# Two chained cross-attentions on eight cores: first keys and mix with plain waits, and new engine orders

## The chip, the cores and the metric

The kernel runs on all 8 cores of one Trainium2 chip, two dies of four cores. The cores don't exchange anything: cores 2b and 2b+1 compute batch b, each one every second row of x. The metric is the device time in microseconds of the slowest core. Verdicts faster and slower begin at 2%.

## The reference

```python
# x: (4, 1024, 256), ctx: (4, 154, 256), all float32
def layer0(left, right, Wq, Wk, Wv):                 # one head of 256
    q, k, v = left @ Wq, right @ Wk, right @ Wv
    attn = softmax(q @ k.T * 256 ** -0.5)
    return attn @ v + left

def layer1(Q, K, V, W_Q, W_K, W_V, W_O, gamma, beta):    # 16 heads of 64
    scores = heads(Q @ W_Q) @ heads(K @ W_K).T / 8 + causal_mask
    out = concat(softmax(scores) @ heads(V @ W_V)) @ W_O
    x = Q + out
    return layernorm(x, eps=1e-5) * gamma + beta

y = layer0(x, ctx, Wq, Wk, Wv)
result = layer1(y, ctx, ctx, W_Q, W_K, W_V, W_O, gamma, beta)
```

## The kernel before

Each core holds 512 rows of x, transposed, in four row tiles of 128, and all 154 rows of the context.

Layer 0. `keys0` is the product of Wk and the context, `mix` the product of Wq and `keys0`, so that `scores0 t` of row tile t is one product of x and `mix`. A softmax follows (`max0`, `exp0`, `inverse0`, `norm0`), a transposition (`turn0`) and the product with the values (`values0_main` for the first 128 rows of the context, `values0_tail` for the last 26, then `y 0` and `y 1`, one for each half of the features). `y_add` adds x.

Layer 1. The heads go in 4 groups of 4. A step s (16 of them) is one group on one row tile, and `scores s pair` are two of its heads. `queries p` and `keys g` make the inputs, `turn s` transposes the probabilities, `attend p` multiplies with the values for two heads, `attend_tail` does the same for the last 26 rows of the context, `project p t` adds a pair's share of the output of row tile t into a bank, `keep t` adds y there. The last two attends are cut in halves (`attend_half p half`: row tiles 0 and 1, or 2 and 3). The layer norm of tiles 0 and 1 goes first, then tile 2, then tile 3 (`moments`, `centre`, `deviation`, `rstd`, `result` 0 to 2).

Precision. Most products are made of three fp32r passes, high times high, high times low and low times high. So a matrix is copied twice: a rounded copy (names in `_hi`: `wq_hi c`, `wv_hi c`, `wo_hi c` for a quarter of a weight, `queries_hi`, `keys_hi`, `turn0_hi`, ...), and what the rounding left (`_lo`). Plain fp32 products show as two instructions each.

The order of work. Each engine has its list in `ORDERS`, written out, and takes its items strictly in that order; semaphores join the lists. `PLACES` gives each product one of eight PSUM banks, and before PE writes a bank it waits until the user before it has been emptied (`free_bank`, `emptied`). A rounded copy of a weight can stand in the list of ACT, DVE or POOL. Such a copy first waits for its load (`wq_in`, `wv_in`, `wo_in`), and what is behind it in the same list waits too. The loads are issued by SP one after the other: head (Wk and context), wq0, x0, x1, wv0, then 512 KB blocks wk0, wq0_cols (tile wq_raw, rounded as `wq_hi 0` and `1`), wk1, wv0_cols, wv1_cols, wq1_cols (`wq_hi 2` and `3`), the mask, wo0 (tile wo_raw, `wo_hi 0` and `1`), wo1, and gamma and beta.

The start. PE multiplies a block of zeros until the first load is there (`warm`: 8 products, 16 instructions, L989). `keys0` follows (L976), one half into each of two banks; ACT copies half 0 out, DVE half 1 (L700). In `mix_first` (L1008) PE waits for half 0 alone, makes the two products with it, then waits for half 1. `scores_first` (L1035) does the same with the two halves of `mix`. Between them `stay_warm` multiplies zeros again (2 products, 4 instructions of 64 columns, L994).

In the trace some tiles share memory and carry another's name: the weights wk and wv lie in pt_main, the rounded wv in cT, the transposed probabilities of layer 0 in q_last.

Of the kernel before, what the change touches and what calls it, by code (L numbers as in the profile page):

```python
# [13 lines left out]
H, DK = 16, 64  # L14
# [16 lines left out]
WARM = 8  # L31
FILL = 2
# [16 lines left out]
    ("warm",): "scores0", ("attend", 0): "scores1", ("attend", 1): "job1", ("attend", 2): "job0",  # L49
    ("attend", 3): "scores1", ("attend", 4): "job1", ("attend", 5): "turned_tail",  # L50
    ("attend_half", 6, 0): "turned_main", ("attend_half", 6, 1): "scores0", ("attend_half", 7, 0): "turned_tail",
    ("attend_half", 7, 1): "turned_main", ("keys", 0): "job0", ("keys", 1): "scores0", ("keys", 2): "turned_tail",
    ("keys", 3): "turned_main", ("queries", 0): "scores1", ("queries", 1): "job0", ("queries", 2): "job1",
    ("queries", 3): "scores1", ("queries", 4): "acc0", ("queries", 5): "scores0", ("queries", 6): "job0",
    ("queries", 7): "job1", ("scores", 0, 0): "turned_main", ("scores", 0, 1): "scores0",
    ("scores", 1, 0): "scores1", ("scores", 1, 1): "acc1", ("scores", 10, 0): "turned_tail",
    ("scores", 10, 1): "acc1", ("scores", 11, 0): "scores0", ("scores", 11, 1): "turned_main",
    ("scores", 12, 0): "acc1", ("scores", 12, 1): "job0", ("scores", 13, 0): "job1",
    ("scores", 13, 1): "turned_main", ("scores", 14, 0): "scores0", ("scores", 14, 1): "scores1",
    ("scores", 15, 0): "job0", ("scores", 15, 1): "scores1", ("scores", 2, 0): "turned_tail",  # L60
    ("scores", 2, 1): "job0", ("scores", 3, 0): "scores0", ("scores", 3, 1): "acc0",
    ("scores", 4, 0): "turned_tail", ("scores", 4, 1): "turned_main", ("scores", 5, 0): "scores1",
    ("scores", 5, 1): "job1", ("scores", 6, 0): "turned_main", ("scores", 6, 1): "acc1",
    ("scores", 7, 0): "turned_tail", ("scores", 7, 1): "job0", ("scores", 8, 0): "turned_main",
    ("scores", 8, 1): "scores0", ("scores", 9, 0): "turned_tail", ("scores", 9, 1): "scores1",
    ("scores0", 0): "scores0", ("scores0", 1): "job1", ("scores0", 2): "job0", ("scores0", 3): "acc1",
    ("tail", 0): "job0", ("tail", 1): "acc1", ("tail", 2): "turned_tail", ("tail", 3): "job1",
    ("tail_last",): "job1", ("turn", 0): "scores0", ("turn", 1): "turned_tail", ("turn", 10): "scores0",
    ("turn", 11): "scores1", ("turn", 12): "turned_main", ("turn", 13): "scores0", ("turn", 14): "job0",
    ("turn", 15): "scores1", ("turn", 2): "scores0", ("turn", 3): "acc1", ("turn", 4): "turned_tail",  # L70
    ("turn", 5): "acc0", ("turn", 6): "scores0", ("turn", 7): "turned_main", ("turn", 8): "job1",
    ("turn", 9): "scores0", ("turn0_main",): "scores1", ("turn0_tail",): "job1", ("values", 0): "turned_main",
    ("values", 1): "turned_tail", ("values0_main",): "turned_tail", ("values0_tail",): "acc0",
    ("values_tail",): "acc1", ("y", 0): "job1", ("y", 1): "scores1",
# [11 lines left out]
        attend_tail 0, scores 7 0, scores 7 1, attend_tail 1, attend 0, attend 1, scores 8 0, turn 4,
        scores 8 1, queries 6, scores 9 0, turn 5, scores 9 1, turn 6, keep 0, keep 1, project 0 1, turn 7,
        project 1 0, scores 10 0, project 0 0, queries 7, attend_tail 2, scores 10 1, scores 11 0,
        attend_tail 3, scores 11 1, attend 2, attend 3, scores 12 0, turn 8, scores 12 1, turn 9,
        scores 13 0, scores 13 1, project 3 1, turn 10, project 3 0, turn 11, project 2 0, project 1 1,  # L90
        keep 2, scores 14 0, scores 14 1, scores 15 0, project 2 1, project 2 2, attend_tail 4,
        attend_tail 5, attend 4, attend 5, project 1 2, turn 12, scores 15 1, turn 13, project 5 0,
        project 5 2, project 4 0, project 4 1, attend_half_tail 6 0, attend_half_tail 7 0, project 5 1,
        attend_half 6 0, attend_half 7 0, turn 14, project 0 2, project 4 2, turn 15, project 6 1,
        project 3 2, project 7 1, project 6 0, attend_half_tail 6 1, project 7 0, attend_half_tail 7 1,
# [1226 lines left out]
```

## Time and profile before

| what | us |
|---|---|
| time before, median of 2 runs | 87.7 (87.62 to 87.78) |
| the profiled execution | 87.64 |
| its span, first to last instruction, slowest core (7) | 85.8 |
| spans of the eight cores | 84.8 to 85.8 |
| PE busy in the span (core 7) | 79.6, 93% |
| DVE, ACT, POOL busy | 65.4, 62.8, 56.1 |

The time of the execution is 1.84 us more than the span of its slowest core. A span is counted on each core from its own first instruction. PE busy counts matmuls with their modelled ends, so that a stretch of PE can show as full and still hold short waits.

### The profile page before, as it was taken

Reading aid. Unit: us, or ns where it says so; the run is one execution under the profiler, and the core shown is the slowest. Engines: PE = TensorE matmul, PEld = TensorE weight load, DVE = VectorE, ACT = ScalarE, POOL = GpSimd, SP = SyncE. Lnnn points to the kernel's source line nnn. Section 1 sums busy time; section 2 is a strip of 40 time slices with the busy share of each in tenths; the row PEclk is TensorE's granted clock in tenths of the full one; section 3 lists DMA queues with packets and bytes.
Section 4 is the critical chain, followed back from the end, with each engine's and each line's share of the span. In section 5 each row is a group of like instructions: output and inputs, shape, how many; then the busy total and the mean of one; then the engine's idle time right before and its main releaser. Section 6 shows DMA issues by size and latency. Waiting matters only on the chain.

```text
span 85.8 us, 1727 instructions; the slowest of 8 cores (84.8 to 85.8 us)
## 1 busy us (share of the span) xinstructions
PE 79.6 (93%) x548; PEld 66.6 (78%) x548; DVE 65.4 (76%) x157; ACT 62.8 (73%) x212; POOL 56.1 (65%) x78
## 2 busy tenths in 40 slices
PE   5999899799999999999999999999999999999910
PEld 5998659595899788898729998849995696997900
DVE  1011749979899999999998998899995593369990
ACT  6011458936599999999999999998796987944110
POOL 4999001987993999999969899588468339400000
PEclk9999999999999999999999999999999999999999
DMA  1999999999300000000000000000000000000311
GB/s 26 285 172 286 315 302 342 269 312 361 138 0 8 0 0 0 0 8 0 0 4 0 0 8 0 0 0 0 4 0 0 0 8 0 0 0 0 118 65 61
DMA packets 2744, 6.63 MB, mean 77 GB/s; under 512 B 304, under 2 KB 944, under 8 KB 2736
## 3 DMA queue, kind: packets, MB, share of 16 engines
q1 hardware_dynamic: 2736, 6.54, 25.0%
q8 instruction: 4, 0.07, 0.3%
q14 instruction: 4, 0.03, 0.1%
HBM read 6.01 MB, written 0.52 MB: 76 GB/s over the span
## 4 chain that ended last, share of the span: by engine, by line
PE 75%; DVE 10%; DMA 9%; issue 2%; SPq 1%; ACT 1%
PE acc L952 10%; DMA x_halves<-packed_dram 9%; PE job L964 5%; PE scores L1150 4%; PE job L1185 3%; PE scores L964 3%; PE job L969 2%; PE turned_main L952 2%; PE scores L1185 2%; PE turned_tail L952 2%; DVE x_halves L867 2%; DVE yT L882 2%; DVE stats L856 2%; PE scores L969 2%; PE scores L1141 1%
## 5 line engine op out<-in xcount | busy, mean ns | idle before, releaser
L407 POOL TENSOR_TENSOR probs<-exps,inv_sums 128x512 f32<-128x512 f32 (+1 forms) x32 | 21.7, 698 | 7.4 <-DVE inv_sums L813 7.4
L413 POOL TENSOR_TENSOR wq_lo<-wq_raw,wq_hi 128x512 fp32r<-128x512 f32 x4 | 5.1, 1290 | 6.3 <-DVE wq_hi L751 6.3
L590 ACT ACTIVATE exps<-scores,neg_max 128x154 f32<-128x154 f32 x20 | 7.8, 411 | 0.9 <-DVE neg_max L807 0.8
L952 PE MATMUL acc<-wo_hi,cT_hi 128*128 128x256 f32 x24 | 7.6, 315 | 0.0
L952 PE MATMUL acc<-wo_hi,cT_lo 128*128 128x256 f32 x24 | 6.7, 280 | 0.0
L952 PE MATMUL acc<-wo_lo,cT_hi 128*128 128x256 f32 x24 | 6.7, 280 | 0.0
L413 POOL TENSOR_TENSOR wo_lo<-wo_raw,wo_hi 128x512 fp32r<-128x512 f32 x4 | 5.1, 1283 | 1.1 <-DVE wo_hi L756 1.1
L413 POOL TENSOR_TENSOR cT_lo<-pt_main,cT_hi 128x512 fp32r<-128x512 f32 x4 | 5.6, 1395 | 0.1
L952 PEld LDWEIGHTS acc<-wo_hi,cT_hi 128*128 128x128 f32 x24 | 4.5, 189 | 0.8 <-issue 0.8
L1150 PE MATMUL scores<-ident,probs 128*128 128x128 f32 x32 | 4.9, 275 | 0.0
L989 PE MATMUL scores<-yT 128*128 128x128 f32 x16 | 3.8, 431 | 1.1 <-DVE yT L885 1.1
L807 DVE TENSOR_REDUCE neg_max<-scores 128x2 f32<-128x308 f32 x10 | 4.6, 472 | 0.2
L590 ACT ACTIVATE exps<-turned_main,neg_max 128x154 f32<-128x154 f32 x12 | 4.7, 421 | 0.0
L590 ACT ACTIVATE exps<-job,neg_max 128x154 f32<-128x154 f32 x12 | 4.6, 398 | 0.1
L952 PEld LDWEIGHTS acc<-wo_lo,cT_hi 128*128 128x128 f32 x24 | 4.6, 190 | 0.0
L590 ACT ACTIVATION_READ_ACCUMULATOR exps<-scores,neg_max 128x1 f32 x20 | 4.5, 227 | 0.0
L952 PEld LDWEIGHTS acc<-wo_hi,cT_lo 128*128 128x128 f32 x24 | 4.5, 188 | 0.0
L989 PEld LDWEIGHTS scores<-yT 128*128 128x128 f32 x16 | 3.5, 330 | 1.1 <-DVE yT L885 1.1
L700 DVE TENSOR_SCALAR keys<-turned_main 128x154 f32<-128x154 f32 x1 | 0.3, 319 | 4.9 <-PE turned_main L976 4.9
L696 DVE TENSOR_TENSOR pt_tail<-job,pt_tail 64x256 fp32r<-64x256 f32 (+2 forms) x7 | 3.7, 535 | 0.2
L590 ACT ACTIVATE exps<-turned_tail,neg_max 128x154 f32<-128x154 f32 x10 | 3.9, 403 | 0.1
L590 ACT ACTIVATE exps<-acc,neg_max 128x154 f32<-128x154 f32 x10 | 3.9, 410 | 0.0
(315 smaller groups left out, 297.6 us busy)
## 6 DMA issues: line engine op xcount, KB each, us to landing
pt_main<-packed_dram SPq DMA_DIRECT2D x4, 512.0 KB, 11.5
wq_raw<-packed_dram SPq DMA_DIRECT2D x2, 512.0 KB, 11.3
wo_raw<-packed_dram SPq DMA_DIRECT2D x2, 512.0 KB, 14.1
x_halves<-packed_dram SPq DMA_DIRECT2D x2, 256.0 KB, 6.7
out_dram<-yT SPq DMA_DIRECT2D x4, 128.0 KB, 1.8
head<-packed_dram SPq DMA_DIRECT2D x1, 416.0 KB, 3.5
wq_s<-packed_dram SPq DMA_DIRECT2D x1, 256.0 KB, 4.2
wv_s<-packed_dram SPq DMA_DIRECT2D x1, 256.0 KB, 7.4
```

The source lines that it names most:

```text
L407: last = pool.tensor_tensor(dst, exps[:, s % RING, :, first:first + width], inv_sums[:, t, :].unsqueeze(2).broadcast_to([P, HG, width]), A ...
L413: return pool.tensor_tensor(dst, whole, hi.bitcast(F32), ALU.subtract)
L590: last = act.activation(exps[:, s % RING, h, :], bank_of("scores", s, pair)[:, a * J:(a + 1) * J], ACT.Exp, bias=neg_max[:, t, h:h + 1], a ...
L696: return dve.tensor_tensor(dst, whole, hi.bitcast(F32), ALU.subtract)
L807: dve.tensor_reduce(neg_max[:, t, 2 * pair:2 * pair + 2], two, AX.X, ALU.max, negate=True)\
L856: dve.bn_stats(stats[:, t, :], sums_of(t)).then_inc(stats_ready, 1)
L952: last = pe.matmul(dst, a, b, start=start and k == 0 and m == 0, stop=stop and k == n - 1 and m == 2, skip_group_check=not (start and stop))
L964: pe.matmul(dst, left[k][m], right[k][0], start=k == 0 and m == 0, stop=False, skip_group_check=not stop)
L969: last = pe.matmul(dst, left[k][0], right[k][1], start=False, stop=stop and k == n - 1, skip_group_check=not stop)
L989: pe.matmul(bank_of("warm")[:, 0:P], zeros, zeros, start=True, stop=True)
L1150: last = pe.transpose(bank_of("turn", s)[:, h * P:(h + 1) * P], probs[:, s % RING, h * JM:(h + 1) * JM], ident[:, :])
L1185: last = pe.matmul(rows[a * DK:(a + 1) * DK, :], v_main[:, (HG * g + h) * DK:(HG * g + h + 1) * DK], pt_main[:, g % 2, h, :], start=False, ...
```

## The change

`keys0` and `mix` are waited for as wholes: PE starts `mix` only when both halves of `keys0` are copied, and the first `scores0` when both halves of `mix` are. `stay_warm` is gone, and `warm` makes 7 products instead of 8. All four lists and all places are new. The computation is the same. What moves, as far as it is spoken of below:

- PE: `keys 1` stands behind `y 0` and `y 1`; `keys 0` writes bank acc0, whose user before it is `values0_tail`; `keep 3` stands ahead of the last halves; `scores 15 1` ahead of `turn 12`.
- DVE: `wq_hi 1` ahead of `values0_lo` and `turn0_lo`, `wq_hi 0` no longer there; three more `turned_out`, among them those of steps 13 to 15; `max 15 1` ahead of `attend_lo 5`.
- ACT: `wq_hi 0` ahead of `turn0_hi`, then `wv_hi 1`; `wq_hi 2` and `wo_hi 0` between `queries_hi 0` and `queries_hi 1`; `wo_hi 2` at step 8; `keys_twice` of groups 1 and 2 (before: 1 and 3); three fewer `turned_out`, `wv_hi 2` gone; the table for the square root behind `attend_half_hi 7 0`.
- POOL: three rounded copies fewer; `ctx_lo` first; `norm 15` ahead of `wo_lo 3`.

```diff
-WARM = 8
-FILL = 2
+WARM = 7
...
-    ("attend_half", 7, 1): "turned_main", ("keys", 0): "job0", ("keys", 1): "scores0", ("keys", 2): "turned_tail",
...
+    ("attend_half", 7, 1): "job1", ("keys", 0): "acc0", ("keys", 1): "job0", ("keys", 2): "acc1",
...
     "tensor": """
         warm, keys0, mix, scores0 0, scores0 1, scores0 2, values0_main, scores0 3, turn0 0, values0_tail,
-        turn0 1, turn0 2, turn0 3, keys 0, keys 1, y 0, y 1, keys 2, queries 0, queries 1, scores 0 0,
...
+        turn0 1, turn0 2, turn0 3, keys 0, y 0, y 1, keys 1, keys 2, queries 0, queries 1, scores 0 0,
+        queries 2, scores 0 1, scores 1 0, scores 1 1, scores 2 0, queries 3, scores 2 1, scores 3 0,
...
     "scalar": """
-        keys0_out, mix_out, exp0 0, exp0 1, exp0 2, exp0 3, ctx_hi, values0_hi, turn0_hi, keys_hi 0,
-        keys_hi 1, y_hi 0, y_hi 1, keys_hi 2, queries_hi 0, queries_hi 1, keys_twice 1, wv_hi 2,
...
+        keys0_out, mix_out, exp0 0, exp0 1, exp0 2, exp0 3, values0_hi, ctx_hi, wq_hi 0, turn0_hi, wv_hi 1,
+        keys_hi 0, y_hi 0, y_hi 1, keys_hi 1, keys_hi 2, queries_hi 0, wq_hi 2, wo_hi 0, queries_hi 1,
+        keys_twice 1, queries_hi 2, exp 0 0, exp 0 1, exp 1 0, queries_hi 3, exp 1 1, exp 2 0, exp 2 1,
...
     "vector": """
-        max0 3, norm0 2, inverse0 3, norm0 3, values0_lo, wq_hi 0, wq_hi 1, turn0_lo, keys_lo 0, y_add 0,
...
+        inverse0 2, inverse0 3, norm0 2, norm0 3, wq_hi 1, values0_lo, turn0_lo, y_add 0, y_add 1,
+        keys_lo 0, y_lo 0, y_lo 1, keys_lo 1, queries_lo 0, keys_lo 2, queries_lo 1, max 0 0, max 0 1,
...
-            def stay_warm():
-
-                for _ in range(FILL):
-                    pe.matmul(bank_of("warm")[:, 0:DK], zeros, zeros[:, 0:DK], start=True, stop=True)
-
...
             def mix_first():
+                pe.wait_ge(wq0_in, 16)
+                for half in keys0_out:
+                    pe.wait_ge(half, 1)
                 for k in range(KD):
-                    if k == 0:
-                        pe.wait_ge(wq0_in, 16)
-                    pe.wait_ge(keys0_out[k], 1)
                     for m in range(KD):
...
-                stay_warm()
...
                 first = t % 2 * P
+                if t == 0:
+                    for half in mix_out:
+                        pe.wait_ge(half, 1)
                 for k in range(KD):
-                    if t == 0:
-                        pe.wait_ge(mix_out[k], 1)
```

## Rows read from the trace of the kernel before

**Rows 1.** The cores of the profiled execution: span, mean granted clock of TensorE.
```profile
core 3: 85.6 us, clock 0.989
core 4: 85.7 us, clock 0.992
...
core 7: 85.8 us, clock 1.000
```

**Rows 2.** The chain that ended last, core 7: start, duration, what.
```profile
2.11 7.34 DMA x_halves<-packed_dram
...
76.76 0.78 DVE stats L856 x2
...
83.20 0.49 DVE yT L882
```

**Rows 3.** The first 10 us of core 7 in order of time: start, duration, engine.
```profile
1.05 3.78 PE L989 MATMUL scores<-yT 128*128 128x128 f32 x16 [1.05 <-DVE yT L885]
...
4.63 0.84 PE L976 MATMUL job<-head 128*128 128x154 f32 x4
...
6.03 0.32 DVE L700 TENSOR_SCALAR keys<-turned_main 128x154 f32<-128x154 f32 x1 [4.88 <-PE turned_main L976]
...
7.08 0.55 PE L994 MATMUL scores<-yT 128*128 128x64 f32 x4
...
9.49 0.79 PE L1035 MATMUL job<-mix,x_halves 128*128 128x154 f32 x4 [0.40 <-DMA x_halves<-packed_dram]
```

**Rows 4.** The tile head on core 7: its load (durations ns, first and last start), landing.
```profile
L357 SPq DMA_DIRECT2D head<-packed_dram x1: 383/383/383, 0.7 to 0.7; - x1
...
DMA to landing us min/median/max: 3.5/3.5/3.5
```

**Rows 5.** Core 3 from 12 to 26 us in order of time.
```profile
12.88 1.21 PE L976 MATMUL job<-head,pt_main 128*128 128x154 f32 x8
12.97 0.42 DVE L696 TENSOR_TENSOR v_tail<-acc,v_tail 32x256 fp32r<-32x256 f32 x1
...
13.93 1.21 PE L976 MATMUL scores<-head,pt_main 128*128 128x154 f32 x8
13.99 0.77 DVE L751 CAST wq_hi<-wq_raw 128x512 fp32r<-128x512 f32 x2 [0.60 <-DMA wq_raw<-packed_dram]
...
16.29 0.47 PE L964 MATMUL job<-q_last,v_main_hi 128*128 128x512 f32 x1 [1.15 <-issue]
...
21.32 0.60 ACT L484 ACTIVATE qT_hi<-scores 128x512 fp32r<-128x512 f32 x1 [0.66 <-PE scores L969]
...
21.95 0.69 DVE L696 TENSOR_TENSOR qT_lo<-scores,qT_hi 128x512 fp32r<-128x512 f32 x1 [0.34 <-ACT qT_hi L484]
...
24.30 0.63 ACT L484 ACTIVATE cT_hi<-pt_main 128x512 fp32r<-128x512 f32 x1
...
24.74 0.30 PE L952 MATMUL scores<-keys_hi,qT_hi 128*128 128x308 f32 x1
```

**Rows 6.** The tile wo_raw on core 3: its two loads and their landing.
```profile
L357 SPq DMA_DIRECT2D wo_raw<-packed_dram x2: 634/652/669, 7.2 to 7.9; - x2
...
DMA to landing us min/median/max: 16.1/16.4/16.7
```

**Rows 7.** The chain again, core 7, three of its steps on PE.
```profile
33.60 0.38 PE turned_main L1135
...
35.96 0.14 PE job L1135
...
67.49 0.56 PE acc L952 x3
```

**Rows 8.** Busy time from 25.0 to 76.7 us, core 7.
```profile
25.00:76.70 51.70, 51.69 (x377) 42.95 (x376) 44.20 (x100) 48.24 (x177) 39.28 (x56) 1.00 0.01 2
```

**Rows 9.** POOL on core 7 near the end of the attention.
```profile
69.99 1.36 POOL L407 TENSOR_TENSOR probs<-exps,inv_sums 128x512 f32<-128x512 f32 x2 [2.69 <-DVE inv_sums L813]
```

**Rows 10.** The first keys on core 4, in order of time.
```profile
4.63 1.23 PE L976 MATMUL job<-head 128*128 128x154 f32 x4
```

More of the change, by code:

```diff
@@ L53 @@
[L53 to L74, printed above, removed]
+    ("warm",): "scores0", ("attend", 0): "acc0", ("attend", 1): "job1", ("attend", 2): "turned_tail",
@@ new lines @@
+    ("attend", 3): "job0", ("attend", 4): "turned_main", ("attend", 5): "turned_tail",
+    ("attend_half", 6, 0): "scores0", ("attend_half", 6, 1): "job0", ("attend_half", 7, 0): "job1",
+    ("attend_half", 7, 1): "job1", ("keys", 0): "acc0", ("keys", 1): "job0", ("keys", 2): "acc1",
+    ("keys", 3): "acc1", ("queries", 0): "job1", ("queries", 1): "turned_tail", ("queries", 2): "job1",
+    ("queries", 3): "turned_main", ("queries", 4): "scores0", ("queries", 5): "turned_main",
+    ("queries", 6): "turned_main", ("queries", 7): "acc1", ("scores", 0, 0): "job0", ("scores", 0, 1): "acc0",
@@ L86 @@
[L86 to L95, printed above, removed]
@@ new lines @@
+        queries 2, scores 0 1, scores 1 0, scores 1 1, scores 2 0, queries 3, scores 2 1, scores 3 0,
+        keys 3, scores 3 1, scores 4 0, values 0, turn 0, scores 4 1, values_tail, queries 4, turn 1,
+        turn 2, turn 3, scores 5 0, queries 5, scores 5 1, values 1, scores 6 0, attend_tail 0, scores 6 1,
+        scores 7 0, attend_tail 1, attend 0, attend 1, scores 7 1, queries 6, keep 0, keep 1, scores 8 0,
+        scores 8 1, turn 4, project 1 0, project 0 0, scores 9 0, turn 5, turn 6, project 1 1, project 0 1,
@@ new lines @@
+        turn 7, queries 7, scores 9 1, scores 10 0, scores 10 1, attend_tail 2, scores 11 0, attend_tail 3,
+        attend 2, attend 3, scores 11 1, keep 2, project 1 2, turn 8, scores 12 0, turn 9, scores 12 1,
+        project 2 2, project 2 0, scores 13 0, project 3 2, turn 10, turn 11, scores 13 1, project 2 1,
+        project 3 1, scores 14 0, project 3 0, scores 14 1, attend_tail 4, scores 15 0, attend_tail 5,
+        attend 4, attend 5, scores 15 1, turn 12, keep 3, turn 13, project 4 1, project 2 3, turn 14,
```

80 lines of the change are left out of this document (43 added, 37 removed), and 7 rows, old and new, of the table PLACES.

## The prediction

> **What bounds the kernel now.** I read the spans of the cores first [rows 1]: they differ by a microsecond, so the time is set by what makes one core late, not by the work alone. Then the chain of the slowest core [rows 2]: from 2.11 to 9.45 us it is the load of x1, from then on PE to 76.76, then DVE's layer norms to 83.69, then the last store. Between 25 and 76.7 us PE shows as busy throughout, ACT in 48.2 of 51.7 us [rows 8]. So there are three stretches: a start of loads and short chains until y is made, 52 us in which PE's own work sets the pace and ACT is close behind, and a tail of 6.9 us on DVE.
>
> The reader is to see in the start that cores are late for different reasons. Core 7 waits 0.40 us for x1 at 9.49 [rows 3]. Core 3 has no such wait; its PE stands 1.15 us ahead of y, at 16.29, because DVE could start rounding wq_raw only at 13.99, when that load landed, and turn0_lo was behind it [rows 5]. The same happens on core 4, a third of a microsecond less. From the first product of y on, PE is equally fast on all cores.
>
> **Warm, keys0, mix.** The 16 instructions of warm take from 1.05 to 4.63, so 0.224 us each [rows 3]; two fewer end at 4.18. The head is issued at 0.7 and lands 3.5 later [rows 4], so keys0 starts near 4.3: 0.3 us earlier, less where the head is late. Against that, mix waits for DVE's copy, which starts at 6.03 and takes 0.32 [rows 3], instead of ACT's: it started at 5.96 and would start at 6.4, 0.45 later; and the first two instructions of scores0, 0.26 us, no longer run beside the second copy of mix. The four zero matmuls span 0.55 us [rows 3] but stand inside the wait for these copies; leaving them out is worth nothing, and costs nothing unless the clock needs them (below). Net +0.3 to +0.4 us at scores0. On core 7 this lies wholly under the load of x1: scores0 0 and 1 would end at about 9.3, x1 is there at 9.45. Cost there 0. On cores 3 and 4 it lies under the next wait.
>
> **The copies of wq in front of y.** This is the first term that counts. DVE now does wq_hi 1 ahead of values0_lo, and keys 0 writes acc0, so PE's keys 0 waits for values0_lo. On core 3: wq_raw there at 13.99, half of the 0.77 us for two copies, two times 0.42 and a little between them for values0_lo: 15.3. Keys 0 takes 1.05 (12.88 to 13.93), so y starts at 16.35, as before at 16.29 [rows 5]. But keys 1, another 1.05, has moved behind y, where it was hidden in the wait. From y to the end of scores 0 1 core 3 took 16.29 to 24.74 [rows 5], 8.45 us, with some 0.5 us of waits for the copies of y in it, which keys 1 now fills. So scores 0 1 ends at 16.35 + 8.45 + 1.05 - 0.5 = 25.35: +0.6 us. Core 4 the same. On core 7 wq_raw lands 1.2 us earlier and y is bound by turn0_lo as before, whose bank no longer has to wait for the tail part: I take 0, between -0.2 and +0.2.
>
> **wo_hi 0 in front of queries_hi 1.** The second term. ACT reaches wo_hi 0 near 23.1 on core 3 (queries_hi 0 and one copy behind queries 0). There wo_raw is issued at 7.2 and lands 16.1 to 16.7 later, at 23.3 to 23.9 [rows 6]. Behind it stand queries_hi 1 on ACT and queries_lo 1 on DVE, and PE's scores 0 1 waits for both: 23.9 + 0.63 + 0.60 + 0.69 [rows 5] = 25.8, and its last matmul ends at 25.95 instead of 25.35. So +0.6 (0 to +0.6) on core 3, in all +1.2. On the other cores wo_raw is there around 22 to 23, and the wait is nothing or is in their slack.
>
> The Trainium skill (TensorE: Matmul & The Clock Gate, section on engine queue depths) says that ACT and DVE work strictly first in, first out while PE may pull weight loads ahead. This trace agrees where DVE held turn0_lo behind a late load; by a queue that let the next copy pass, this second term would be 0.
>
> **The long stretch.** The matmuls are the same ones; keep 3 (0.22 us) moves ahead of the point at which the first layer norm may start. So only waits can change. Before, the chain of PE between 25 and 76.7 shows some 1.9 us of them: a first matmul of scores takes 0.14 us unhindered, and 0.34 to 0.38 at three places; of project, 0.56 for three where 0.35 is usual [rows 7]; seven smaller ones of 0.1 to 0.2 each. Half stand behind an attend or are short changes of weights that remain. I followed the new lists item by item with the durations of before, each product against its bank and its copies. I find a wait of 0.2 at queries 5 (bank of scores 4 1), about 0.15 behind each pair of attends, and 0.45 at attend_half_tail 6 1, whose bank needs the last low copy of the tail; nothing larger. At the end norm 14 on POOL came 2.69 us late before, since inverse 14 was queued behind other DVE work [rows 9]; with max 15 1 and inverse 15 moved up this slack becomes harmless, but PE had projects to do meanwhile, so it gains little. Sum: 1.9 less 1.0, less 0.22: -0.7 us. Bounds -1.2 (hardly a wait left) and +0.6 (a few waits that I don't see). POOL loses three copies and ACT gains some 1.6 us up to step 7 (four copies and a second keys_twice against the wv copy and turned_outs); I cost that at nothing, since ACT lags the scores by several tiles and gives it back by step 15; if it doesn't, see the first rival.
>
> **The tail.** The same operations stand between the end of project 7 of tiles 0 and 1 and the last store. The square root now comes ahead of the half copies, with its table loaded behind attend_half_hi 7 0 in a gap. 0, plus or minus 0.2.
>
> **Sum.** Core 3: 85.6 + 1.2 - 0.7 = 86.1. Core 4: 85.7 + 0.6 - 0.7 = 85.6. Core 7: 85.8 - 0.7 = 85.1. So core 3, or whichever core gets its late blocks last, sets the time: 86.1 + 1.84 around the span is 87.9; the runs' median is 0.06 above the profiled execution, so 88.0. That is no change by the 2% (1.75 us) that a measurement of this kernel can tell.
>
> **Rivals.** (1) ACT becomes the bound, and the kernel is slower. Place: steps 4 to 7, where ACT gets its extra 1.6 us and has hardly a gap. It decides once exp lags so far that PE waits for banks; from there each further microsecond of ACT is one of PE. Price 0.5 to 2.3 on top (all of the extra work and the gain of 0.7 lost): 88.4 to 90.2, around 89.2. For it: ACT's 93% over the stretch [rows 8]. Against: it idles near the end, and turned_outs leave it there.
>
> (2) The clock rises later. The granted clock reads 0.99 to 1.00 [rows 1], but four instructions of keys0 span 1.23 us on core 4 [rows 10] where eight of keys 0 span 1.21 later [rows 5]: 0.257 against 0.131 us, 1.2 GHz against 2.4. PE had been busy since 1.05 then. The change puts idle time of 0.1 to 0.5 us ahead of keys0, mix and scores0. If the low level then lasted through mix and two scores0, 16 instructions at 0.126 more are 2.0 us; through all of scores0 and values0_main 3.9. The first 2.1 us lie under core 4's wait for wq_raw, apart from what the late norm0 adds, so +1 to +3: 88.5 to 90.4. Against: core 3 stood idle for 1.15 us later and its next matmuls kept the high pace [rows 5].
>
> The same page of the Trainium skill, section on the clock gate, has the array start at half rate until a stretch of activity releases it; by that, gaps in the warming could put the release off, which is this rival. No row of the kernel before shows such gaps.
>
> (3) The late blocks are on time. If no core gets wq_raw and wo_raw as late as core 3 did, the two terms shrink to 0.3 and the -0.7 to -1.2 is left: 85.8 + 0.3 - 1.0 + 1.84 = 86.9, from 86.5 to 87.3. Against: two loads on core 3 and one on core 4 were late, and the loads are the same.
>
> **How the numbers follow.** Forecast, 87.3 to 88.4, 0.55. ACT as the bound 0.15, the clock 0.10, loads on time 0.17; 0.03 for faster than that. Most of the rivals' times are still within 2%: faster by over 2% (under 85.9) 0.03, slower (over 89.45) 0.12, same 0.85. The range for 8 in 10 goes from 86.8 to 89.3: it leaves out the fastest loads and the upper ends of rivals 1 and 2.
>
> **What would show it.** Right: on the slowest core DVE waits for wq_raw ahead of wq_hi 1, keys 0 starts behind values0_lo, and ACT waits for wo_raw ahead of wo_hi 0, with scores 0 1 ending over 1 us later than before; core 7's second x1 wait stays; from scores 0 1 to the first stats 0.5 to 1 us less than 51.8. Wrong: warming or mix at the low pace beyond 8 us, PE waits of over 0.5 us between 30 and 60 us with ACT full, or a tail longer than 7.1 us.

## The result and the profile after

| | before | after |
|---|---|---|
| median of all runs, us | 87.8 | 89.1 |
| ratio, after over before | | 1.013, 95% 1.008 to 1.018 |
| span of a core, median of cores and runs | 85.25 (23 runs, beside `old_start` below) | 86.4 (12 runs) |
| time of a run less its slowest span, median | 1.80 | 2.03 |

By the ratio the change loses 1.1 us (0.013 times 87.8); the forecast of 88.0 had a loss of 0.3. The class is no change at 2%, but the interval lies above 1. A ratio, here and below, leaves out the runs in which a core or a whole die was held up, on both sides (the others are the undisturbed runs of the expectations). The profiled execution of after took 91.36 us. One core of it, core 3, ran at the lower clock until 14.1 us, and the parts below are read from the other cores.

Spans and mean granted clock of after's cores, beside [rows 1]:

```profile
core 3: 89.3 us, clock 0.999
...
core 5: 87.8 us, clock 0.992
...
core 7: 86.8 us, clock 0.998
```

PE on core 7, first 10 us in order of time, beside [rows 3]:

```profile
1.05 3.35 PE L987 MATMUL scores<-yT 128*128 128x128 f32 x14 [1.05 <-DVE yT L883]
4.59 0.79 PE L974 MATMUL job<-head 128*128 128x154 f32 x4 [0.18 <-DMA head<-packed_dram]
...
6.41 0.50 PE L1001 MATMUL job<-keys,wq_s 128*128 128x154 f32 x2 [0.50 <-DVE keys L698]
...
8.20 0.76 PE L1028 MATMUL job<-mix,x_halves 128*128 128x154 f32 x4 [0.50 <-DVE mix L703]
...
9.33 0.69 PE L1028 MATMUL job<-mix,x_halves 128*128 128x154 f32 x4
```

keys0 now waits for the load of the head, so the shorter warming gains next to nothing (4.59 against 4.63). Each of the two copies shows as a wait of 0.50. scores0 0 starts at 8.20, and scores0 2 no longer waits for x1.

Core 7 from 12 to 26 us, all engines, beside [rows 5, 6]:

```profile
13.71 0.95 DVE L749 CAST wq_hi<-wq_raw 128x512 fp32r<-128x512 f32 x1 [0.84 <-DMA wq_raw<-packed_dram]
...
15.03 0.42 DVE L694 TENSOR_TENSOR v_tail<-acc,v_tail 32x256 fp32r<-32x256 f32 x1
...
15.60 1.28 PE L974 MATMUL acc<-head,pt_main 128*128 128x154 f32 x8 [2.03 <-DVE v_tail L694]
...
16.62 0.49 PE L962 MATMUL scores<-q_last,v_main_hi 128*128 128x512 f32 x1
...
23.28 0.62 ACT L482 ACTIVATE wo_hi<-wo_raw 128x512 fp32r<-128x512 f32 x1
...
25.57 0.30 PE L950 MATMUL acc<-keys_hi,qT_lo 128*128 128x308 f32 x1
```

keys 0 stands 2.03 us for values0_lo, which stands behind wq_hi 1 and its late load, as forecast for a core with a late load. DVE waits for that load on cores 1, 4 and 7 only; on the five others keys 0 stands 0.6 to 0.7 us for values0_lo all the same. ACT's wo_hi 0 waits for nothing, here and on the seven other cores. On core 5 another load was late, one that the forecast had not looked at, wv0_cols ahead of ACT's wv_hi 1 (its tile shows as cT_hi), and PE stood for yT_hi, so that this core came some 2.2 us later from y to scores 0 1 than the others:

```profile
18.94 0.63 ACT L482 ACTIVATE cT_hi<-pt_main 128x512 fp32r<-128x512 f32 x1 [3.24 <-DMA pt_main<-packed_dram]
...
21.11 0.47 PE L962 MATMUL job<-yT_hi,wq_hi 128*128 128x512 f32 x1 [1.52 <-ACT yT_hi L482]
```

On a core without a late load y now comes sooner behind scores0. Core 2, scores0 0 and y 0, in the kernel before:

```profile
8.32 0.76 PE L1035 MATMUL scores<-mix,x_halves 128*128 128x154 f32 x4
...
16.20 0.47 PE L964 MATMUL job<-q_last,v_main_hi 128*128 128x512 f32 x1 [0.58 <-issue]
```

And in after:

```profile
8.78 0.76 PE L1028 MATMUL job<-mix,x_halves 128*128 128x154 f32 x4 [0.50 <-DVE mix L703]
...
15.74 0.50 PE L962 MATMUL scores<-q_last,v_main_hi 128*128 128x512 f32 x1
```

That is 6.96 us instead of 7.88, and it is so on four cores of after (0, 2, 5, 6) and on four of before.

From the last product of scores 0 1 to the first stats the eight cores of after take 52.25 to 52.34 us, those of before 51.90 to 51.99; from there to the end 6.84 to 6.88 against 6.90 to 6.93. Busy time on core 7 (PE, PEld, DVE, ACT, POOL), beside [rows 8]: PE is as full as before, DVE has 3.4 us more and ACT 1.3 less.

```profile
25.00:76.70 51.70, 51.70 (x373) 42.70 (x373) 47.58 (x105) 46.92 (x174) 39.62 (x55) 1.00 0.01 2
```

Core 3, its first products, beside [rows 10]: the instructions of 154 columns start 0.257 us apart where core 7 has 0.131, so they run at 1.2 GHz and not 2.4, through keys0, mix and scores0 0 to 2. Its y starts at 19.01, some 3 us late.

```profile
5.45 1.23 PE L974 MATMUL turned_main<-head 128*128 128x154 f32 x4
...
10.07 1.36 PE L1028 MATMUL job<-mix,x_halves 128*128 128x154 f32 x4 [0.50 <-DVE mix L703]
...
12.26 1.23 PE L1028 MATMUL job<-mix,x_halves 128*128 128x154 f32 x4
```

The granted clock of that stretch is given as 1.00 (core 3; busy times as above, here from 4.2 to 13.3 us, then the clock, DMA share and GB/s):

```profile
4.20:13.30 9.10, 8.10 (x30) 7.34 (x30) 1.65 (x6) 1.52 (x6) 4.19 (x6) 1.00 0.97 270
```

### The profile page after: what moved, and what is told of

Its sections match the earlier page's. It is cut to its first block, busy times and chain, and to the rows that moved or that the text cites. A ratio compares the mean times of both kernels' runs of the same rounds, so it can differ in the third digit from the quotient of the medians.

```text
span 89.3 us, 1717 instructions; the slowest of 8 cores (85.6 to 89.3 us)
## 1 busy us (share of the span) xinstructions
PE 82.6 (92%) x542; PEld 69.2 (78%) x542; DVE 66.8 (75%) x159; ACT 63.3 (71%) x213; POOL 54.0 (60%) x75
## 4 chain that ended last, share of the span: by engine, by line
PE 88%; DVE 7%; issue 1%; ACT 1%
PE acc L950 12%; PE acc L974 4%; PE scores L987 4%; PE scores L950 4%; PE turned_main L962 3%; PE job L1028 3%; PE job L974 3%; PE job L950 3%; PE scores L962 2%; PE scores L1128 2%; PE turned_tail L1178 2%; PE scores L1143 2%; PE job L962 2%; PE scores L1134 2%; PE turned_tail L1143 2%; PE job L1143 2%
## 5 line engine op out<-in xcount | busy, mean ns | idle before, releaser
L588 ACT ACTIVATE exps<-scores,neg_max 128x154 f32<-128x154 f32 x24 | 9.3, 404 | 0.2
L588 ACT ACTIVATE exps<-job,neg_max 128x154 f32<-128x154 f32 x20 | 7.7, 404 | 0.8 <-DVE neg_max L805 0.6
L411 POOL TENSOR_TENSOR ctx_lo<-head,ctx_hi 128x256 fp32r<-128x256 f32 x1 | 0.7, 724 | 9.0 <-ACT ctx_hi L482 9.0
L805 DVE TENSOR_REDUCE neg_max<-scores 128x2 f32<-128x308 f32 x12 | 5.4, 468 | 0.1
L482 ACT ACTIVATE pt_tail<-job 64x256 fp32r<-64x256 f32 (+2 forms) x7 | 3.3, 472 | 2.8 <-PE job L1149 2.7
L588 ACT ACTIVATION_READ_ACCUMULATOR exps<-scores,neg_max 128x1 f32 x24 | 5.3, 221 | 0.0
L805 DVE TENSOR_REDUCE neg_max<-job 128x2 f32<-128x308 f32 x10 | 4.7, 476 | 0.3
L636 ACT ACTIVATE deviation<-mean_var,eps 128x1 f32<-128x1 f32 (+1 forms) x3 | 0.9, 295 | 4.9 <-DVE mean_var L857 4.9
L974 PE MATMUL acc<-head,pt_main 128*128 128x154 f32 x24 | 3.7, 297 | 0.7 <-DVE v_tail L694 0.7
L588 ACT ACTIVATION_READ_ACCUMULATOR exps<-job,neg_max 128x1 f32 x20 | 4.4, 218 | 0.0
```

The lines of the kernel that those rows point to most:

```text
L411: return pool.tensor_tensor(dst, whole, hi.bitcast(F32), ALU.subtract)
L482: return act.activation(dst, src, ACT.Copy, scale=scale)
L588: last = act.activation(exps[:, s % RING, h, :], bank_of("scores", s, pair)[:, a * J:(a + 1) * J], ACT.Exp, bias=neg_max[:, t, h:h + 1], a ...
L805: dve.tensor_reduce(neg_max[:, t, 2 * pair:2 * pair + 2], two, AX.X, ALU.max, negate=True)\
L974: last = pe.matmul(dst, left(k), right(k), start=k == 0, stop=k == KD - 1, **more)
```

## The experiments

Medians of spans below are over all cores and runs of a kernel; a ratio is to the kernel before, run beside it. "Stretch" is the time from the last product of scores 0 1 to the first stats, and "y to scores 0 1" runs from the start of y to the start of that product.

**The two halves of the change.** `old_start`: new lists and places, start code of before. `old_lists`: the reverse.

```diff
 # old_start                          # old_lists
+WARM = 8; FILL = 2; mix_first and    +PLACES and ORDERS of before,
+scores_first of before               +the rest of after
```

> New lists and places, but the start of the kernel before: 8 warming products, the zeros behind mix, and mix and scores0 each begun with the first half alone. My theory: the start code costs about 1 us at scores0 (in the trace of after mix begins 2.1 us behind keys0 instead of 1.3, and scores0 1.8 behind mix instead of 1.5), of which the wait for values0_lo and for wq_raw hides one half or more, so this kernel takes 88.2 to 88.7 us, 0.2 to 0.6 less than the changed kernel in its undisturbed runs (88.6 to 89.1), and its scores 0 1 still come 0.6 to 0.8 later behind y than before, its long stretch still takes 52.2 to 52.4 us. First rival: the whole loss is in the start code: 87.6 to 87.9. Second rival: the start code is hidden altogether: 88.7 to 89.0. As to the clock: if the gaps ahead of mix and scores0 are what keeps a core at the low pace until 13 us in some runs of the changed kernel (spans near 89), no core does that here; if the lists or chance do it, it happens in about one run of three.

Measured: ratio 1.0084 (1.0016 to 1.0153), three of its runs 88.3 to 88.4 and one 89.4, median span 85.8, y to scores 0 1 9.0 to 9.2, stretch 52.25 to 52.31, 2.02 outside the span. As my theory had it, with four runs in the ratio. As to the clock: cores were 2 us or more behind the median of their run in 4 of 12 runs, as in after. But five of these six cores have a mean granted clock of 0.96 to 0.98, so their clock fell later in the run; only one (88.5 us, 0.999) can be of core 3's kind, where all four in after have 0.99 to 1.00. Against the gaps as the whole cause: the kernel before has such cores, near 1, in 3 of the 23 runs beside this kernel, and `pool_waits` below, with the same gaps as after, in none of 12. No trace of a second such core was taken, and the cause stays open.

> The opposite half: the lists and places of the kernel before, with the new start code (plain waits, no zeros, 7 warming products). My theory: scores0 comes about 1 us later on cores that don't wait for x1 and y 0.3 to 0.5 later on early cores, hardly later on the late ones; from y on as before (y to scores 0 1 8.1 to 8.5 us, long stretch 51.9 to 52.0): 87.8 to 88.2 us. First rival, the loss is all in the start code: 88.6 to 89.1. Second rival, hidden altogether: 87.6 to 87.8. Clock: by the theory of the gaps a core is at the low pace until about 13 us in one run of three, with a span near 88.5; by the lists or chance as often as in the kernel before.

Measured: 1.0116 (1.005 to 1.0183), median span 86.1, upper quarter from 87.2 up; stretch 51.86 to 51.93, 1.80 outside the span. So the 0.3 of the stretch and the 0.2 outside the span come with the lists alone. The time missed my range: four of the five runs in the ratio took 89.0 to 89.2 us, as the first rival had it. The trace shows that it is not the start code alone. On cores 2, 3 and 6 y to scores 0 1 took 9.3 to 9.4 us, on the others 8.1 to 8.4. Core 6, all engines:

```profile
19.70 0.62 POOL L417 CAST wq_hi<-wq_raw 128x512 fp32r<-128x512 f32 x1
19.77 2.78 DVE L695 TENSOR_TENSOR yT_lo<-yT,yT_hi 128x512 fp32r<-128x512 f32 x2
...
20.28 1.72 POOL L412 TENSOR_TENSOR cT_lo<-pt_main,cT_hi 128x512 fp32r<-128x512 f32 x1
...
21.95 1.74 POOL L412 TENSOR_TENSOR wq_lo<-wq_raw,wq_hi 128x512 fp32r<-128x512 f32 x1
...
22.60 0.50 PE L968 MATMUL scores<-yT_lo,wq_hi 128*128 128x512 f32 x1 [1.07 <-DVE yT_lo L695]
```

The two yT_lo take 2.78 us beside POOL's operations, and POOL's subtractions 1.72 and 1.74 instead of 1.29; PE stands 1.07 for them.

**POOL held back beside yT_lo.** Old lists and new start, one wait more:

```diff
             def round_wq(c):          # POOL
+                if c == 2:
+                    pool.wait_ge(y_lo, KD)
                 pool.wait_ge(wq_in[c // 2], 16)
```

> The run with the old lists and the new start, with one wait more: POOL waits for y_lo ahead of wq_hi 2. In that run three of eight cores came 1.1 us later to scores 0 1 than the others: there DVE took 2.7 us for the two yT_lo, beside three copies and subtractions on POOL, instead of 1.5 to 1.7, and PE stood 1.0 for it in queries 0. My theory: DVE and POOL hinder each other in these operations on SBUF alone, and which of them meet is decided by how late y is. With POOL held back, yT_lo takes 1.3 to 1.5 us on every core (up to 1.7 where wv_hi 1 falls on it), y to scores 0 1 8.1 to 8.4 us on all eight, and the upper quarter of the spans of the cores comes down from 87.2 to 86.3 or less; undisturbed runs 87.8 to 88.3. POOL's delay of up to 1.5 us lies in its idle time ahead of norm 0. Rival: the late cores are late for another reason, such as the clock, and yT_lo is only slow because it comes late: 1 core in 5 still 1.2 us above the median; or POOL's delay reaches values 0 and PE waits there.

Core 6 again, all engines:

```profile
18.75 0.61 POOL L433 CAST cT_hi<-pt_main 128x512 fp32r<-128x512 f32 x1
18.85 0.69 DVE L741 TENSOR_TENSOR yT<-scores,x_halves 128x512 f32<-128x512 f32 x1 [0.24 <-PE scores L1055]
19.46 1.48 DVE L697 TENSOR_TENSOR yT_lo<-yT,yT_hi 128x512 fp32r<-128x512 f32 x2
...
21.00 0.62 POOL L419 CAST wq_hi<-wq_raw 128x512 fp32r<-128x512 f32 x1 [1.64 <-DVE yT_lo L697]
```

yT_lo took 1.47 or 1.48 on all eight cores, y to scores 0 1 8.07 to 8.11, and the median span fell from 86.1 to 85.65 (in the runs of the ratio from 85.9 to 85.6), its upper quarter from 87.2 to 86.0 (from 86.3 to 85.9); ratio 1.004 (1.0013 to 1.0066) instead of 1.0116. The theory holds. y_add (0.69), which takes one operand from PSUM, is not lengthened by the cast beside it.

The Trainium skill (SBUF — State Buffer, section on who interferes with whom) has DVE and GpSimd share a pair of ports, so that a DVE instruction with two inputs in SBUF and a GpSimd instruction that reads SBUF keep each other out, and so do a DVE copy or cast in a mode with both ports and GpSimd. The trace agrees: 2.78 us against 1.48 for two such subtractions, and no more than the usual 0.69 for one with a PSUM input. The forecast did not weigh this.

**The same wait in the kernel before.**

> The kernel before, with the one wait more: POOL waits for y_lo ahead of wq_hi 2. In the kernel before the two yT_lo take 1.5 to 1.9 us, with POOL working beside them on every core. With the old lists and the new start the wait brought them to 1.48 on every core and took the late cores away (18 of 96 core spans over 1.2 us above the median became 1 of 96). My theory: the same pairing costs the kernel before up to 0.4 us on each core, and over 1 us on those whose y comes late: yT_lo 1.5 everywhere, y to scores 0 1 8.1 on all cores (it was 8.1 to 8.5), median span of the cores 85.0 to 85.2 instead of 85.2, the upper tenth 85.7 instead of 85.9 to 86.4; undisturbed runs 87.3 to 87.6 us, ratio 0.994 to 1.000. This also gives the price of the new start alone, by the run with the old lists, the new start and the wait (87.8 to 88.1): 0.4 to 0.6. Rival: in the kernel before the late cores have other causes, and the wait costs as much as it saves: ratio 1.000 to 1.005, late cores as before.

Measured: 0.9957 (0.9913 to 1.0001), as expected but not clear of no gain, yT_lo 1.47 to 1.48 (before: 1.48 to 1.91), y to scores 0 1 8.07 to 8.10, median span 85.0. Against the run above only the start code differs: scores0 starts at 8.09 (median of the cores) and 8.61 with the new start, y at 15.98 and 16.51, the span is 85.0 and 85.65. So the new start code costs 0.5 us at scores0, and all of it arrives at y. With the new lists it is the same: after has y 0.57 later than `old_start`.

**What lies between y and scores 0 1 in the new lists.** Three runs on after.

```diff
 # keys1_front
-keys 0, y 0, y 1, keys 1        ("keys",0): acc0, ("keys",1): job0, ("queries",0): job1
+keys 0, keys 1, y 0, y 1        ("keys",0): job1, ("keys",1): acc0, ("queries",0): job0
-keys_hi 0, y_hi 0, y_hi 1, keys_hi 1      +keys_hi 0, keys_hi 1, y_hi 0, y_hi 1
 # wv_behind (alone, on after)
-wv_hi 1, keys_hi 0, y_hi 0, y_hi 1,       +keys_hi 0, y_hi 0, y_hi 1, wv_hi 1,
 # copies_back: keys1_front and, on ACT,
+keys_hi 2, wv_hi 1, queries_hi 0, queries_hi 1, wq_hi 2, ... queries_hi 3, wo_hi 0
```

> The changed kernel with keys 0 in a bank that is free (job1), keys 1 directly behind it in acc0, both ahead of y, queries 0 in job0, and keys_hi 1 ahead of y_hi on ACT. So keys 0 no longer waits for values0_lo, and keys 1 fills that wait. My theory: y starts within 0.2 us of where the changed kernel has it, and scores 0 1 follow 8.1 to 8.5 us behind y instead of 8.9 to 9.2: 0.5 to 0.7 us less, 88.1 to 88.4 us. Rival: there is no wait long enough, keys 1 pushes y back by its 1.05 us and little comes back behind it: 88.9 to 89.4.

Measured: y to scores 0 1 9.3 us on six cores, 9.8 and 10.0 on two, ratio 1.019 (1.011 to 1.027). My theory fell. The time is the rival's, but not for its reason: y starts at 15.77 (median of the cores), as in after (15.76).

> The changed kernel with one item moved on ACT: wv_hi 1 behind y_hi 1 instead of ahead of keys_hi 0. My theory: ACT's wait for that load (3.2 us on one core, with PE 1.5 us late at queries 0 there, and 0.3 to 0.6 on others) no longer holds y_hi, so on a core with a late load scores 0 1 come at most 9.2 us behind y; the slowest core is another one in most runs, so the time falls by 0.1 to 0.3, to 88.5 to 88.8, and no undisturbed run is over 89.2. Rival: the load is on time or in the slack in nearly all runs: within 0.1 of the changed kernel. A second rival: wv_hi 1 then stands in front of queries_hi 0 with its 0.63 us and costs as much: 0.2 to 0.6 more.

Measured: y to scores 0 1 9.1 to 9.4 on all cores, median span 86.45 (after 86.4), ratio 1.026 (1.015 to 1.036, three runs). No gain. By the spans the first rival is nearest; the ratio is higher than after's, but the intervals overlap.

> The run with both products of keys ahead of y, and on ACT besides: wv_hi 1 behind keys_hi 2, wq_hi 2 behind queries_hi 1, wo_hi 0 behind queries_hi 3. With the keys alone moved forward, scores 0 1 still came 9.3 us behind y: PE then waited 0.3 to 0.4 for yT_hi ahead of queries 0 and ran queries 0 to scores 0 1 in 6.0 us instead of 5.2. My theory: the two parts cover each other. ACT's four extra copies of weights (0.5 us each) stand ahead of y_hi and of queries_hi 1, and keys 1 behind y is what PE does meanwhile; so only both together give anything: y to scores 0 1 8.1 to 8.5 us, scores 0 1 0.7 to 1.0 earlier than with the keys alone, median span of the cores 85.6 to 86.0 instead of 86.7, undisturbed runs 87.9 to 88.5 us. Rival: the copies only move their cost to a later place, where exp is late and PE waits for banks: y to scores 0 1 as forecast, but the stretch behind it 0.5 or more above 52.3, and the time unchanged.

Measured: y to scores 0 1 9.3 on six cores, 9.65 and 10.2 on two (there POOL's work falls on yT_lo, which takes 1.68 and 2.19), stretch 52.7 to 52.8, 0.5 more than in after, ratio 1.023 (1.018 to 1.028). My theory fell too; the longer stretch is the rival's. Core 3, DVE and PE:

```profile
18.21 0.69 DVE L738 TENSOR_TENSOR yT<-scores,x_halves 128x512 f32<-128x512 f32 x1 [0.24 <-PE scores L1052]
18.82 0.95 DVE L761 SCALAR_TENSOR_TENSOR keys_lo<-job,keys_hi 64x308 fp32r<-64x308 f32 x2
19.80 1.33 DVE L694 TENSOR_TENSOR yT_lo<-yT,yT_hi 128x512 fp32r<-128x512 f32 x2
...
20.59 1.10 PE L967 MATMUL job<-yT_lo,wq_hi 128*128 128x512 f32 x2 [0.24 <-DVE yT_lo L694]
```

DVE has keys_lo 0, 0.95 us, between y_add and y_lo; in the lists of before it came ahead of y_add. queries 0 takes 2.57 us, where it takes 1.49 to 1.62 in after on all cores but core 5. So moving keys 1 or ACT's copies frees nothing. I read it so that keys 1 behind y fills a gap that the order on DVE makes; this is not shown, since keys_lo 0 ahead of y_add was not tried in the new lists.

> The new lists with the keys and the four copies moved as in the run with the copies moved back, and with the start code of the kernel before. If the start code, and the copies of weights on ACT, are the two losses up to scores 0 1, this kernel has what is good in the new lists (POOL is quiet while DVE makes yT_lo) without them: median span of the cores 85.0 to 85.4, undisturbed runs 87.2 to 87.7 us, against 87.3 to 87.9 for the kernel before; what is left against it are 0.3 us in the long stretch and 0.2 outside the span. Rival: the losses overlap (the start is hidden under the wait for values0_lo or x1), and it stays at 87.9 to 88.4.

Measured: 1.019 (1.015 to 1.024), median span 86.5, y to scores 0 1 9.2 to 9.3 on six cores, stretch 52.7 to 52.8: the losses of `copies_back`, and above the range of the rival too.

**Attends parted.** Is what PE loses in the long stretch waits, as the forecast read it, or the price of going from one kind of product to another?

```diff
-attend 0, attend 1, scores 7 1      (also 2, 3, scores 11 1; 4, 5, scores 15 1)
+attend 0, scores 7 1, attend 1
```

> The changed kernel with attend 0, 2 and 4 parted from attend 1, 3 and 5 by the scores that stood behind the pair (scores 7 1, 11 1, 15 1). In the traces no item of PE behind scores 0 1 waits for a copy or a bank by more than 0.2 us, in either kernel; what is above the shortest duration of each kind (4.8 us in all before, 5.1 after) stands where PE goes from one kind of product to another, and behind an attend above all: an attend followed by another kind takes 0.96 us instead of 0.91, the scores behind it 0.43 instead of 0.32, and what stands ahead of an attend 0.09 more. My theory: these are fixed costs of the change of kind. Three more changes cost 3 x 0.25: stretch from scores 0 1 to the first stats 52.3 + 0.75 = 53.0 to 53.1 us on every core. Rival (my forecast's reading): they are waits for copies, of the tails above all, and the products in between give the copies time: 52.0 to 52.3.

PE on core 7 in after; the first number is the start, so that the distance to the next row's is what an item takes:

```profile
43.32 1.08 PE L1178 MATMUL acc<-pt_main,v_main 128*64 128x512 f32 x4
44.23 1.03 PE L1178 MATMUL job<-pt_main,v_main 128*64 128x512 f32 x4
45.18 0.41 PE L1128 MATMUL scores<-keys_lo,qT_hi 128*128 128x308 f32 x1
...
45.61 0.43 PE L962 MATMUL turned_main<-yT_hi,wq_hi 128*128 128x512 f32 x1
```

And with the attends parted:

```profile
42.51 1.08 PE L1178 MATMUL acc<-pt_main,v_main 128*64 128x512 f32 x4
43.52 0.41 PE L1128 MATMUL scores<-keys_lo,qT_hi 128*128 128x308 f32 x1
...
44.04 1.08 PE L1178 MATMUL job<-pt_main,v_main 128*64 128x512 f32 x4
45.05 0.50 PE L962 MATMUL turned_main<-yT_hi,wq_hi 128*128 128x512 f32 x1
```

The three items take 2.29 us together in after (43.32 to 45.61) and 2.54 parted, with no idle time at any of them. The third group does the same (2.29 and 2.54). The second takes 2.30 and 2.72 to 2.74, since scores 11 1 stands 0.2 us more for a bank that ACT is still reading (core 7, both engines):

```profile
56.44 0.21 ACT L588 ACTIVATION_READ_ACCUMULATOR exps<-job,neg_max 128x1 f32 x1
...
56.71 0.41 PE L1128 MATMUL job<-keys_lo,qT_hi 128*128 128x308 f32 x1
```

The stretch took 53.14 to 53.23 on all eight cores, 0.88 more: three times 0.25 and this one wait, less 0.05 elsewhere. So parting two attends has a fixed price of 0.25 us that is no wait; one run, but eight cores agree within 0.02. The Trainium skill (TensorEngine Tiling (Array Packing), key properties) says that going over to another tiling mode of the array drains it, and the attends are the products with 64 columns of weights (128*64). That this is the price here is not shown. The attends are also plain fp32 products between fp32r ones, and the rows of before and after have the same price without another tiling: scores take 0.11 us above their shortest behind an attend, as much behind keys 3 (plain fp32, 128*128), 0.09 behind most turns, and 0.01 behind a project (fp32r, 128*128).

**Other orders for the kernel before.** `turn_first`: DVE does turn0_lo before wq_hi, keys_lo 0 behind y_lo, and queries_lo 0 and 1 ahead of keys_lo 1 and 2. `wq_on_pool`: POOL rounds wq_hi 0 and 1. In both y 0 has a bank of its own, and POOL waits for y_lo. `later_wait`: that wait stands further back.

```diff
 # turn_first, DVE                                              # wq_on_pool
-wq_hi 0, wq_hi 1, turn0_lo, keys_lo 0, y_add 0, ... y_lo 1     DVE: -wq_hi 0, wq_hi 1
+turn0_lo, wq_hi 0, wq_hi 1, y_add 0, ... y_lo 1, keys_lo 0     POOL: -wq_lo 0, wq_lo 1, wv_hi 0, ctx_lo
 ("y", 0): job1 -> turned_main                                        +ctx_lo, wq_hi 0, wq_hi 1, wq_lo 0, wq_lo 1,
 POOL: ctx_lo first; the wait for y_lo ahead of wq_lo 1               +(wait for y_lo) wv_hi 0
 # later_wait = wq_on_pool, the wait ahead of wq_hi 2
```

> The kernel before, with another order in front of y instead of the changed one. DVE does turn0_lo ahead of wq_hi 0 and 1, and both y_add and y_lo ahead of keys_lo 0; y 0 gets a bank of its own (turned_main), so that it no longer waits for the low copy of the tail; on POOL ctx_lo goes first and wq_lo 1 waits for y_lo, so that POOL is quiet beside yT_lo. The names of two banks are exchanged behind it, so that each layer 1 product keeps its neighbours. My theory, from the rows of the old lists (PE free at 14.7, low copy of turn0 there at 14.7 to 14.8 when it is no longer behind wq_hi, y at 15.5 to 16.3): y starts 0.5 to 1.0 earlier, scores 0 1 0.6 to 0.9 earlier, median span of the cores 84.3 to 84.7 instead of 85.2, undisturbed runs 86.5 to 87.0 us, faster than both kernels; the stretch behind stays at 51.9 to 52.1. Rival: wq_lo 0, on POOL behind the later wq_hi 0, is there too late for queries 0, or POOL, 2 us later with wv_lo, holds values 0 and norm 0: y to scores 0 1 over 8.8, or the stretch over 52.3, and the time within 0.3 of the kernel before.

Measured: y at 15.2 (median of the cores) and scores 0 1 at 23.3, both 0.8 earlier than in the kernel before with the wait; but the stretch took 53.7 to 53.8, and the ratio is 1.0074 (1.0029 to 1.012). My theory held up to scores 0 1 and missed the rest. Core 7, all engines:

```profile
24.60 0.39 ACT L592 ACTIVATE exps<-turned_main,neg_max 128x154 f32<-128x154 f32 x1 [0.76 <-DVE neg_max L809]
...
25.50 1.31 PE L978 MATMUL turned_main<-head,pt_main 128*128 128x154 f32 x8 [0.49 <-ACT exps L592]
...
26.27 1.72 DVE L775 CAST keys_hi<-keys_hi 64x308 fp32r<-64x308 f32 x2
```

The first max is late, ACT's exp behind it, and PE stands 0.49 for the bank. And keys_twice 2, two copies from SBUF to SBUF, takes 1.72 beside POOL where the kernel before has 0.66; keys_lo 3 comes behind it, and PE stands 0.75 for it at 30.79.

> The kernel before with wq_hi 0 and 1 taken from DVE, where they stood ahead of turn0_lo, and given to POOL (ctx_lo, wq_hi 0, wq_hi 1, wq_lo 0, wq_lo 1, then a wait for y_lo ahead of wv_hi 0), and y 0 in a bank of its own (turned_main). DVE keeps the order of the kernel before for all else, keys_lo 0 ahead of y_add 0 too. The run with turn0_lo first had y 0.8 to 1.1 us earlier and scores 0 1 0.8 to 1.2 earlier, and lost 1.85 us behind it, because DVE had keys_lo 0 and keys_lo 2 between it and the first max, which came 0.5 us behind scores 0 1 instead of 0.5 ahead of it. My theory: what decides is DVE's work between y and the first max; here it is what it was in the kernel before, less the 0.76 us of wq_hi, so the gain stays: scores 0 1 0.6 to 1.0 earlier (22.8 to 23.9 us instead of 23.6 to 25.0), stretch behind it 51.9 to 52.2, median span of the cores 84.1 to 84.6, undisturbed runs 86.3 to 86.9 us, ratio 0.985 to 0.992. Rival: the gain at y is taken back whatever DVE does, because the exponentials on ACT or the copies on POOL (two more, and idle until y_lo) set the pace behind scores 0 1: stretch 52.5 or more, ratio 0.995 to 1.005.

Measured: scores 0 1 at 23.0 to 24.2, stretch 52.7 to 52.8, ratio 1.0005 (0.9964 to 1.0047). Core 7, all engines:

```profile
26.05 1.29 POOL L413 TENSOR_TENSOR cT_lo<-pt_main,cT_hi 128x512 fp32r<-128x512 f32 x1
26.11 1.75 DVE L775 CAST keys_hi<-keys_hi 64x308 fp32r<-64x308 f32 x2
27.89 0.18 DVE L815 RECIPROCAL inv_sums<-sums 128x4 f32<-128x4 f32 x1
...
30.67 0.47 PE L954 MATMUL turned_main<-cT_hi,ctx_hi 128*128 128x512 f32 x1 [0.51 <-DVE keys_lo L765]
```

So the rival was right that the gain is taken back. The cause looks like a second meeting of the two engines, at another place; the next run moves it.

> The run with wq_hi 0 and 1 on POOL, but POOL waits for y_lo only ahead of wq_hi 2, behind the casts of wv, instead of ahead of wv_hi 0. In that run scores 0 1 came 0.6 to 1.2 us earlier and the stretch behind it took 52.75 instead of 51.9: DVE's keys_twice 2, two copies from SBUF to SBUF, took 1.75 us beside POOL's last subtraction of wv (0.66 in the kernel before, where POOL is idle then), and inverse 0, the next max and keys_lo 3 came later, so that PE stood 0.5 us ahead of values 0. POOL was late because it stood 2.8 us idle until y_lo. My theory: with POOL some 1 us earlier, keys_twice 2 mostly finds it idle: 0.66 to 1.0 us, stretch 51.9 to 52.3; yT_lo 1.3 to 1.7, as wv_hi 1 can fall on it; scores 0 1 at 22.9 to 24.1; median span of the cores 84.4 to 84.8, undisturbed runs 86.6 to 87.1 us, ratio 0.988 to 0.995. Rival: what takes the gain back is ACT or DVE as such and not the pairing: keys_twice 2 short, but the stretch 52.5 or more and the ratio 0.997 to 1.003.

Core 7, POOL and DVE:

```profile
24.83 1.28 POOL L413 TENSOR_TENSOR cT_lo<-pt_main,cT_hi 128x512 fp32r<-128x512 f32 x1
25.99 0.66 DVE L775 CAST keys_hi<-keys_hi 64x308 fp32r<-64x308 f32 x2
```

Core 3, the core on which the two still met most:

```profile
25.04 1.26 POOL L413 TENSOR_TENSOR cT_lo<-pt_main,cT_hi 128x512 fp32r<-128x512 f32 x1
25.55 1.28 DVE L775 CAST keys_hi<-keys_hi 64x308 fp32r<-64x308 f32 x2
```

Core 7's stretch is 51.93 and core 3's 52.29; the six others have 51.87 to 51.96. Median span 84.7, ratio 0.988 (0.983 to 0.994), as expected: the interval lies below 1, though the gain is within the 2%, and after has 1.013.

## Why the forecast was right and wrong

The time fell into the range for 8 in 10 and into the class, but for other reasons than the sum gave. It had +1.2 for two late loads and -0.7 for the long stretch. By the ratio after takes 88.9 us, which lies outside the 87.3 to 88.4 of the forecast itself, in the upper part that the range had for rivals 1 and 2; neither of them made it in the runs of the ratio. That was luck. Of the signs named for being right one came, DVE's wait for wq_raw with keys 0 behind values0_lo; the wait for wo_raw, core 7's second wait for x1 and the shorter stretch did not.

**Start.** Net 0.3 to 0.4 at scores0, hidden under x1 and under wq_raw: wrong. The size was 0.52, and none of it was hidden: with nothing else changed, y comes 0.53 later. x1 was on time on core 7 of after, and y hangs on the chain from scores0 over the softmax and turn0 on five of its eight cores, not on a load. I had taken two cores of one execution, one bound by each load, for the rule.

**wq_hi 1, values0_lo, keys 0.** DVE waits for wq_raw on three cores and keys 0 for values0_lo on all, as forecast; y to scores 0 1 was to be 8.9 (8.3 on core 3, and 0.55) and is 8.9 to 9.2 on seven cores. So the loss behind y is right in place and size. Wrong was "y starts as before": where no load is late, y comes 6.96 us behind the start of scores0 and not 7.88. The new lists gain 0.9 ahead of y and lose 0.8 behind it, so the term was not +0.6 but -0.1 (scores 0 1 in the profiled executions of `old_start` and before: 24.31 and 24.42, medians of the cores) to 0.25 (worked out below). DVE has one rounding fewer ahead of turn0_lo, and y 0 a bank that turn0_lo's tail part does not hold; `turn_first` and `wq_on_pool`, which take both roundings from there and change that bank in the old lists, have 7.04.

**wo_hi 0.** +0.6 for a late wo_raw: wrong, it was on time on all cores. The late load on ACT was wv_hi 1's, 1.5 us of PE on one core of eight, and it was not in the sum.

**The long stretch.** -0.7 forecast, +0.35 measured: the term that failed most, by 1.05 us. The step was to read 1.9 us of PE stalls [rows 7] as waits that new lists can halve. For the attends it is shown that they are prices of changes between kinds of products: parting a pair costs 0.25 with no wait in it. For the rest it is argued: from the starts of PE's items (medians of the cores), what is above the shortest duration of each kind adds to 4.7 us before and 5.0 after, and no single excess is over 0.3. The 0.3 more is spread over tails of attends (+0.5 in all), keep and queries (+0.2), less at the turns and values (-0.3); which order makes which of them no run took apart. keep 3 was counted as 0.22 on top, yet PE sets the end of the tail too, so moving it could not lengthen the whole.

**Tail.** 0 plus or minus 0.2: right, -0.06.

**Outside the span.** Taken as 1.84 and unchanged: it is 2.00 to 2.05 in every kernel with the new lists and 1.78 to 1.81 in every one with the old, whatever the start. Why stays open.

**Rivals.** ACT did not become the bound: it is 1.3 us less busy, and late in the stretch it waits for PE (2.7 us at once). Late blocks on time happened in part, and took away terms that I had added. The clock did rise later on core 3, at the upper end of the price forecast (+3 us), and behind the two gaps that rival 2 named; `pool_waits`, with the same gaps, does not show it in 12 runs, so the gaps alone do not make it. The rival that was missing is the meeting of DVE and POOL: on the old lists it turns the later y into 1.1 us on some cores; the new lists, with POOL idle or short there (yT_lo 1.29 to 1.42 on all cores of after), are spared it.

**The sum as measured.** 0.5 (start), -0.1 to 0.25 (lists up to scores 0 1; the 0.25 is what is left of `old_start`'s 0.55 in the span, less 0.35 and plus 0.06), 0.35 (stretch), -0.06 (tail), 0.2 (outside): 0.9 to 1.24, against 1.1 (0.7 to 1.6) from the ratio.

## What to carry to other kernels

A pause of PE with no releaser at a change between kinds of products can be a price and not a wait, as it was behind the attends here; before an order is credited with removing it, count the changes in both. A delay is hidden only where the row of the cover shows on most cores and executions, not on one.
